# Query rotation split into single operations with later stores, and output weights loaded in four spaced casts: attention and low-rank feed-forward layer on eight cores

### What does this kernel compute?

```python
# h: (8, 4096, 1024); H = 16 heads of DH = 64, of which DR = 16 are rotated; DC = 128
c_kv = h @ W_dkv + b_dkv
c_q = h @ W_dq + b_dq
k = c_kv @ W_uk + b_uk                      # 48 per head
v = c_kv @ W_uv + b_uv                      # 64 per head
q_base = c_q @ W_uq + b_uq                  # 48 per head
q_rot = rotary(c_q @ W_qr + b_qr)           # 16 per head
k_rot = rotary(h @ W_kr + b_kr)
scores = concat(q_base, q_rot) @ concat(k, k_rot).T / 8
out = softmax(scores) @ v
x = layernorm(h + out @ W_o + b_o)
w = int4_round_trip(kernel)                 # scale = max|kernel| / 7
x = layernorm(x + x @ w + bias + (x @ a) @ b)
```

### What was edited?

The rotation of the queries, until now five VectorE operations in one step right behind the second `qr`, becomes five steps (`rope` 0 to 4), two groups apart, so that `qp` steps 0 and 1 come between them. SyncE's two stores of the rotated part become a step of their own (`rs`), 13 groups behind the second `qr`, and the loads from DRAM into `Qsb` another (`qs`), 20 groups behind it or one group behind their `qp`, whichever is later. Secondly, GpSimd no longer casts `W_o` from DRAM to a bf16 copy in DRAM in two transfers before tile 0 and then loads that copy; it casts quarters of `W_o` straight into `wbuf` at groups 12, 26, 40 and 54 of tile 0, and SyncE writes each quarter from there to the copy 12 groups later (`wos`). The copy is read, as before, for tiles 1 and on.

```diff
--- before.py
+++ after.py
@@ -281,6 +281,7 @@
     def at(tile, t, st):
         events.append((tile * 256 + t, len(events), st))
 
+    when_q7 = 4
     for T in range(NQT):
 
 
@@ -289,7 +290,7 @@
         tail, more = T > 0, nx < NQT
         seq = []
         if tail:
-            seq.append((4, ("qp", T, 7)))
+            seq.append((when_q7, ("qp", T, 7)))
             for sub in range(4):
                 for half in range(2):
                     for i in range(4):
@@ -323,7 +324,13 @@
             t += 2.8
         if more:
             at(T, 70.0, ("ql", nx))
-            at(T, when["qr", nx, 1] + 1, ("rope", nx))
+            e = when["qr", nx, 1]
+            for k in range(5):
+                at(T, e + 1 + 2 * k, ("rope", nx, k))
+            at(T, e + 13, ("rs", nx))
+            for p in range(7):
+                at(T, max(when["qp", nx, p] + 1, e + 20), ("qs", nx, p))
+            at(nx, when_q7 + 1, ("qs", nx, 7))
         if tail:
             ap_t = []
             for ph, kind, i in ((1, "o", 3), (2, "f", 4)):
@@ -343,7 +350,8 @@
         at(0, (16 + 7 * (j - 2) if j < 10 else 96 + 10 * (j - 10)) + 2 if j >= 2 else 0.5, ("wl", j))
     at(0, 82, ("ws", 0))
     for c in range(4):
-        at(0, 1.0, ("wo", -1, c))
+        at(0, 12 + 14 * c, ("wo", -1, c))
+        at(0, 24 + 14 * c, ("wos", c))
     events.sort()
     bg_at = {}
     misc_no = {}
@@ -420,18 +428,18 @@
                                  ).then_inc(sem["ld_tabq"], 16)
                     sp.dma_start(out=sin_sb[:, :], in_=dr["sinT"][:, tau:tau + 512]
                                  ).then_inc(sem["ld_tabq"], 16)
-                if st[0] == "rope":
+                if st[0] == "rs":
                     sp.wait_ge(sem["ev_misc"], misc_no["qr", qt, 1] + 1)
                     sp.dma_start(out=rotq_scr[128:256, 512 * par:512 * (par + 1)],
                                  in_=qrc[:, :]).then_inc(sem["st_rqc"], 16)
                     sp.wait_ge(sem["rope_q"], 5 * qt + 5)
                     sp.dma_start(out=rotq_scr[0:128, 512 * par:512 * (par + 1)],
                                  in_=qra[:, :]).then_inc(sem["st_rqa"], 16)
-                if st[0] == "qp":
+                if st[0] == "qs":
                     p = st[2]
                     sp.wait_ge(sem["st_rqc"], 16 * (qt + 1))
                     sp.wait_ge(sem["st_rqa"], 16 * (qt + 1))
-                    sp.wait_ge(sem["ev_misc"], misc_no[st] + 1)
+                    sp.wait_ge(sem["ev_misc"], misc_no["qp", qt, p] + 1)
                     for r0, hh in ((48, 2 * p), (112, 2 * p + 1)):
                         src = rotq_scr[:, 512 * par:512 * (par + 1)].rearrange(
                             "(b j s) c -> b j s c", b=2, j=8)[:, :, hh:hh + 1, :].rearrange(
@@ -473,16 +481,16 @@
                 if s == 0:
                     q_step(("ql", 0))
                 if s == 3:
-                    q_step(("rope", 0))
+                    q_step(("rs", 0))
                 if s >= 4:
 
                     for p in range(NP):
                         if q0_at[2 + p][0] == s - 1 or (s == 4 and q0_at[2 + p][0] < s - 1):
-                            q_step(("qp", 0, p))
+                            q_step(("qs", 0, p))
             rot_load(NSP - 1)
             for p in range(NP):
                 if q0_at[2 + p][0] >= NSP - 1 or NSP == 4:
-                    q_step(("qp", 0, p))
+                    q_step(("qs", 0, p))
 
             def ep_step(P, k):
                 if k == 5:
@@ -526,6 +534,12 @@
                     else:
                         sp.dma_start(out=out_d[512 * qt + 128 * sub:512 * qt + 128 * (sub + 1), :],
                                      in_=Xt(n)).then_inc(st_out[n % 2], 16)
+                if st[0] == "wos":
+
+                    c = st[1]
+                    sp.wait_ge(ld_wo[c], 16)
+                    sp.dma_start(out=wo_p[:, 2048 * c:2048 * (c + 1)],
+                                 in_=wbuf[:, 2048 * c:2048 * (c + 1)]).then_inc(sem["st_wo"], 16)
                 if st[0] == "wl":
                     j = st[1]
                     if j >= 10:
@@ -553,7 +567,7 @@
                 for P, k in ep_at.get(g, ()):
                     ep_step(P, k)
                 for st in bg_at.get(g, ()):
-                    if st[0] in ("ql", "qp", "rope"):
+                    if st[0] in ("ql", "qs", "rs"):
                         q_step(st)
                     else:
                         tail_step(st)
@@ -619,11 +633,6 @@
 
             for par in range(2):
                 gp.wait_ge(ld_krot[par], 16 * NSP)
-            for half in range(2):
-                gp.dma_start(
-                    out=wo_p[:, 4096 * half:4096 * (half + 1)].rearrange("p (j k) -> p j k", k=1024),
-                    in_=dr["W_o"][512 * half:512 * (half + 1), :].rearrange("(j p) k -> p j k", p=128)
-                ).then_inc(sem["st_wo"], 16)
 
             gp.wait_ge(sem["rope_k"], 5 * NSP)
             gp.dma_start(out=bo_sb[:, :], in_=dr["b_o"].partition_broadcast(128)
@@ -664,15 +673,19 @@
                 if st[0] == "wo":
                     qt, c = st[1:]
                     if qt < 0:
-                        gp.wait_ge(sem["st_wo"], 32)
                         gp.wait_ge(sem["mm_cq"], NSP)
+                        gp.dma_start(
+                            out=wbuf[:, 2048 * c:2048 * (c + 1)].rearrange("p (j k) -> p j k", k=1024),
+                            in_=dr["W_o"][256 * c:256 * (c + 1), :].rearrange("(j p) k -> p j k", p=128)
+                        ).then_inc(ld_wo[c], 16)
                     else:
                         gp.wait_ge(sem["mm_misc"], misc_no["f", qt, 3, 1, 4] + 1)
-                    gp.dma_start(out=wbuf[:, 2048 * c:2048 * (c + 1)],
-                                 in_=wo_p[:, 2048 * c:2048 * (c + 1)]).then_inc(ld_wo[c], 16)
+                        gp.dma_start(out=wbuf[:, 2048 * c:2048 * (c + 1)],
+                                     in_=wo_p[:, 2048 * c:2048 * (c + 1)]).then_inc(ld_wo[c], 16)
                 if st[0] == "wf":
                     qt, c = st[1:]
                     gp.wait_ge(sem["st_wf"], 128)
+                    gp.wait_ge(sem["st_wo"], 64)
                     gp.wait_ge(sem["mm_misc"], misc_no["o", qt, 3, 1, 3] + 1)
                     gp.dma_start(out=wbuf[:, 2048 * c:2048 * (c + 1)],
                                  in_=wf_p[:, 2048 * c:2048 * (c + 1)]).then_inc(ld_wf[c], 16)
@@ -1068,13 +1081,24 @@
                     dve.tensor_scalar((qrc if blk else qra)[:, :], bank(7 if qt else 1), bqr_sb[:, blk:blk + 1],
                                       None, op0=ALU.add).then_inc(sem["ev_misc"], 1)
                 if st[0] == "rope":
-                    dve.wait_ge(sem["ld_tabq"], 32 * (qt + 1))
-                    dve.wait_ge(sem["ev_misc"], misc_no["qr", qt, 0] + 1)
-                    if qt:
-                        dve.wait_ge(sem["rope_q"], 5 * qt)
-                    rot_swap(qra[:, :], qrs[:, :], "rope_q")
-                    rot_mult(qra[:, :], qrs[:, :], cos_sb[:, :], sin_sb[:, :], "rope_q", 5 * qt)
-                    rot_add(qra[:, :], qrs[:, :], "rope_q", 5 * qt)
+                    k = st[2]
+                    if k == 0:
+                        dve.wait_ge(sem["ld_tabq"], 32 * (qt + 1))
+                        dve.wait_ge(sem["ev_misc"], misc_no["qr", qt, 0] + 1)
+                        if qt:
+                            dve.wait_ge(sem["rope_q"], 5 * qt)
+                        dve.tensor_copy(qrs[0:64, :], qra[64:128, :]).then_inc(sem["rope_q"], 1)
+                    if k == 1:
+                        dve.tensor_copy(qrs[64:128, :], qra[0:64, :]).then_inc(sem["rope_q"], 1)
+                    if k == 2:
+                        dve.wait_ge(sem["rope_q"], 5 * qt + 2)
+                        dve.tensor_tensor(qra[:, :], qra[:, :], cos_sb[:, :], op=ALU.mult
+                                          ).then_inc(sem["rope_q"], 1)
+                    if k == 3:
+                        dve.tensor_tensor(qrs[:, :], qrs[:, :], sin_sb[:, :], op=ALU.mult
+                                          ).then_inc(sem["rope_q"], 1)
+                    if k == 4:
+                        rot_add(qra[:, :], qrs[:, :], "rope_q", 5 * qt)
                 if st[0] == "qp":
                     p = st[2]
                     dve.wait_ge(sem["mm_misc"], misc_no[st] + 1)
@@ -1114,7 +1138,8 @@
                     if s < NSP and k == 5:
                         rot_add(a, krs, "rope_k", n0)
                     if s == q0_at[1][0] and k == 7:
-                        q_step(("rope", 0))
+                        for i in range(5):
+                            q_step(("rope", 0, i))
 
             def ep_step(P, k):
                 qt, p = P // NP, P % NP
```

### Where does the old version spend its time?

How to read it: one execution, slowest core, us unless ns; L and a number is a source line. 1 busy time by engine, 2 the same in 40 slices (tenths; PEclk the granted TensorE clock), 3 DMA queues, 4 the chain that set the end, 5 groups by cost and what they waited for, 6 DMA issues and landing times.

```text
span 2157.0 us, 61016 instructions; the slowest of 8 cores (2140.2 to 2157.0 us)
## 1 busy us (share of the span) xinstructions
PE 1938.3 (90%) x22544; PEld 708.4 (33%) x22544; DVE 602.7 (28%) x1084; ACT 2016.5 (93%) x2177; POOL 256.6 (12%) x303
## 2 busy tenths in 40 slices
PE   5977888989999999998999999999999999999976
PEld 2422333333333333333333333333333333333323
DVE  2731411232223322222222322323222322322224
ACT  2689999989999999998999999999999999999973
POOL 2000000110011110110111100211111100211021
PEclk9999999999999999999999999999999999999998
DMA  9772300121122211221121211312121311323121
GB/s 166 164 148 80 107 23 27 51 92 43 36 83 67 87 45 53 71 71 69 41 93 50 99 36 36 103 54 81 45 92 48 102 31 41 102 85 118 41 70 39
DMA packets 78681, 155.69 MB, mean 72 GB/s; under 512 B 16192, under 2 KB 46912, under 8 KB 78400
## 3 DMA queue, kind: packets, MB, share of 16 engines
q1 hardware_dynamic: 64672, 106.86, 15.5%
q0 software_dynamic: 13728, 44.93, 8.7%
HBM read 109.75 MB, written 40.76 MB: 70 GB/s over the span
## 4 chain that ended last, share of the span: by engine, by line
ACT 69%; issue 16%; PE 6%; DMA 3%; DVE 2%; ACTq 2%; SPq 1%; POOL 0%; DVEq 0%; POOLq 0%
ACT Psb L1004 69%; ACTq L998 2%; DMA wbuf<-hG 1%; DMA rbc<-rec 1%; SPq L495 1%; PE PS L742 1%; PE PS L916 1%; PE PS L858 1%; PE PS L944 1%; DMA osb<-hG 1%; PE PS L729 1%; PE PS L879 1%; PE PS L774 1%; PE PS L769 1%; PE PS L754 1%
## 5 line engine op out<-in xcount | busy, mean ns | idle before, releaser
L1004 ACT ACTIVATE Psb<-PS 128x1024 bf16<-128x1024 f32 x2048 | 1933.9, 1025 | 34.8 <-PE PS L858 22.5
L858 PE MATMUL PS<-Qsb,Ksb 64*128 64x512 bf16 x4096 | 804.0, 387 | 149.4 <-ACT Psb L1004 138.5
L879 PE MATMUL PS<-Psb,Vsb 128*32 128x512 bf16 x8192 | 634.1, 386 | 0.5 <-ACT Psb L1004 0.5
L858 PEld LDWEIGHTS PS<-Qsb,Ksb 64*128 64x128 bf16 x4096 | 212.9, 93 | 702.5 <-issue 696.4
L889 PE MATMUL PS<-Psb,ones_sb 128*32 128x256 bf16 x8192 | 404.1, 274 | 3.5 <-issue 3.5
L889 PEld LDWEIGHTS PS<-Psb,ones_sb 128*32 128x32 bf16 x8192 | 221.7, 97 | 224.2 <-issue 8.1
L1154 DVE TENSOR_TENSOR X<-PS,X 128x512 f32<-128x512 f32 x112 | 77.5, 692 | 625.5 <-PE PS L835 330.0
L879 PEld LDWEIGHTS PS<-Psb,Vsb 128*32 128x32 bf16 x8192 | 127.9, 94 | 236.5 <-issue 236.5
L831 PE MATMUL PS<-wbuf,osb 128*128 128x512 bf16 x448 | 135.6, 384 | 0.0
L802 PE MATMUL PS<-wbuf,osb 128*128 128x512 bf16 x448 | 135.6, 384 | 0.0
L1126 DVE COPY rec<-PS 128x256 f32<-128x256 f32 x64 | 27.1, 423 | 344.9 <-PE PS L889 344.9
(11 more groups left out here) (111 smaller groups left out, 690.8 us busy)
## 6 DMA issues: line engine op xcount, KB each, us to landing
wbuf<-wo_p POOLq DMA_DIRECT2D x32, 512.0 KB, 7.0
rbc<-rec SPq DMA_DIRECT2D x512, 32.0 KB, 1.8
X<-h SPq DMA_DIRECT2D x28, 512.0 KB, 3.9
x_scr<-X SPq DMA_DIRECT2D x28, 512.0 KB, 2.6
X<-x_scr SPq DMA_DIRECT2D x28, 512.0 KB, 3.4
wbuf<-wf_p POOLq DMA_DIRECT2D x28, 512.0 KB, 6.9
out<-X SPq DMA_DIRECT2D x28, 512.0 KB, 2.6
X<-W_ffn SPq DMA_DIRECT2D x16, 512.0 KB, 4.4
```

The lines of the kernel that those rows point to most:

```text
L858: m = pe.matmul(PS[:, b0 + 512 * hh:b0 + 512 * (hh + 1)], Ksb[rows, k0:k0 + 128], Qsb[rows, 512 * p:512 * (p + 1)], tile_position=(64 * hh ...
L879: pe.matmul(PS[32 * j:32 * (j + 1), b0:b0 + 512], Vsb[:, v0:v0 + 32], Psb[:, p0 + 512 * (j // 2):p0 + 512 * (j // 2 + 1)], start=first and ...
L1004: act.activation(Psb[:, 1024 * (g % 4):1024 * (g % 4 + 1)], PS[:, 1024 * (g % 2):1024 * (g % 2 + 1)], AF.Exp, scale=0.125).then_inc(sem["e ...
```

### How long did it take before?

| what | value |
|---|---|
| time, median of 3 runs (lowest to highest) | 2160.74 us (2158.69 to 2166.31) |
| the profiled execution: its own time | 2158.53 us |
| its span, core 6, the slowest | 2157.0 us |
| spans of the 8 cores | 2140.2 to 2157.0 us |
| busy: TensorE / ScalarE / VectorE / GpSimd | 90% / 93% / 28% / 12% |
| mean granted TensorE clock, core 6 | 0.985 of full |
| chain of waits: exponentials of L1004 | 69% of the span |
| chain of waits: issue (waits that the profile doesn't name) | 16% |
| TensorE busy in products, scores / values / row sums | 804.0 / 634.1 / 404.1 us |

### What did the forecast say?

The prediction took ScalarE's exponentials to bound the kernel, so only gaps before them could be won: 2160.7 us less 10 for the rotation and 1 for the output weights, about 2150 us, between 2143 and 2159.

### Did it help?

The kernel now needs 0.53% less time.

| | before | after |
|---|---|---|
| time, median (lowest to highest) | 2160.74 us (2158.69 to 2170.78, 7 runs) | 2152.59 us (2145.63 to 2216.62, 7 runs) |
| ratio after to before | | 0.9947, 95% interval 0.9926 to 0.9968 |
| profiled execution: time, span of the slowest core | 2158.53 us, 2157.0 us (core 6) | 2154.94 us, 2153.4 us (core 4) |
| spans of the 8 cores | 2140.2 to 2157.0 us | 2136.8 to 2153.4 us |
| TensorE busy / ScalarE busy | 90% / 93% | 87% / 94% |

The ratios of this document leave out runs in which one die's cores stood at a clearly lower granted clock, as in the one of 2216.62 us (four cores at 0.93), though the median above counts it. The kernel is faster by 0.53%, 11.5 us of 2160.7; the median of the six other runs after is 2150.4 us.

What follows compares the result with a forecast made beforehand.

Steps and rivals of the forecast that it cites:

- What bounds the main stage: Main stage: ScalarE's exponentials set the end; only 34.8 us idle, 22.5 of them waiting for a score product, can be won.
- How the rotation costs time: Rotation after tile 0: VectorE's five-operation block delays emptying the bank, TensorE stands 1.88 us, ScalarE idles 1.98 and 1.19 us.
- How much of it: Rotation, tiles 1 to 6: 3 x 3.2 + 3 x 0.5, 11 us, 10 counted won; one operation at most delays an emptying.
- The gaps said to stay: At the rotation: gaps from the normalisation waiting for its transfer stay; no size given.
- The output weights: Tile 0: spacing the loads may save the 2.38 us gap at 144 us on cores having it, 1 us in the mean.
- The way to the other side: Tile 0: SyncE's waits hold back transfers, VectorE is late to the first rotated queries, two or three 2.38 us gaps, 2168 us.

Runs made afterwards that it cites:

- the two profiled kernels with the block: The kernel before (2160.74 us), and that kernel with only the output weights' part of the change: ratio 0.9978.
- the four with the split: Whole change 0.9947; rotation's part alone on the kernel before 0.9980; whole change with group 140's normalisation ten groups later 0.9947; whole change with weight loads really spaced 0.9957.

### Why the prediction came out right in the time and wrong in its parts

The forecast was 2150 us, 2143 to 2159; measured were 2152.59 us (2150.4 us without the longest of the seven runs), and by the ratio 0.53% less where 0.50% had been forecast. The gain has two sources, and the larger is that VectorE, when it comes late to the rotation, now has less work ahead of the next emptying. With the rotation's part alone the slowest core took 0.20% less (ratio 0.9980, 0.9957 to 1.0003), with the output weights' part alone 0.22% less (0.9978, 0.9964 to 0.9992); in the mean of the eight cores that was 5.5 and 2.7 us less. The forecast had put 10 of its 11 us on the first and 1 us on the second. Both terms were mis-sized in opposite directions, and that the sum came out is luck.

**What bounds the main stage: right.** The exponentials on ScalarE set the end, and only the gaps before them can be won. Adding up these gaps over the cores, they fall from 17.5 us per core before to 12.5 us with the change, and the mean time from first to last exponential falls from 1956.5 to 1951.2 us. In these two profiled executions the first exponential started 4.1 us later after the change, so their spans show only 1.3 us of it in the mean of the cores; one profile each can't tell whether that is chance.

**How the rotation costs time: right only behind a wait.** The forecast said that VectorE's five operations in one block hold back the emptying of the one bank that TensorE's background products share, so that the next scores come late. In a core that meets the place in the same state before and after, TensorE's wait falls from 2.37 to 1.09 us and ScalarE's from 2.04 to 0.77 us. But the block alone holds back nothing that shows. Where VectorE had waited less than 0.7 us for the reciprocals ahead of it, ScalarE's gap with the block was 0.2 us in the mean of 29 passes (a pass is one core in one tile); where it had waited 1.6 to 3 us, the gap was 2.9 us, and 0.6 us with the split.

**How much of it: the failed step.** The forecast took the gap of one core in one tile, 3.2 us, as the rotation's own, apart from the gaps of the normalisation's wait, which it said would stay. It multiplied it by three tiles, added 0.5 us for each of three more, and counted 10 of 11 us as won, because one operation at most would stand ahead of an emptying. In that very tile VectorE had stood 2.31 us for the reciprocals right ahead of the rotation: the gap belonged to both. The gaps of tiles 1 to 6 are 12.5 and 13.4 us per core in the two profiled kernels with the block, and 8.2, 9.1, 9.0 and 7.0 us in the four with the split: 12.9 less 8.3, 4.6 us. That is less than half of 10.

The 11 us themselves were near: behind the 115th and 116th exponential of a tile, where the forecast had seen its gaps, stand 9.1 and 9.9 us per core with the block, though here too one core's gap was taken for all (in tile 2 the eight cores had 0.2 to 3.8 us at both places, 2.5 in the mean) and the last three tiles had more than was counted. Of this the split leaves 3.4 us in the mean. The split leaves two operations ahead of the emptying, copies of 0.29 and 1.02 us, and not one; with all five moved as one block behind the first three emptyings the remaining 0.77 us gap was gone too, and the ratio was 0.9927. And the gaps two exponentials earlier, which come from VectorE's wait itself, rose from 3.5 to 4.9 us, as VectorE happened to wait longer in these profiles; why is open.

**The gaps said to stay: right that they stay, wrong in their weight.** The forecast named in half a sentence that gaps from the normalisation waiting for its transfer stay. At group 108 of each tile VectorE waits for the spread reciprocals, which are on their way while GpSimd has just started 2 MB of feed-forward weights, and behind it in VectorE's order stands the emptying of the second rotated product. With only this normalisation put ten groups later the gaps of tiles 1 to 3 fell from 7.5 to 0.6 us and the ratio from 0.9947 to 0.9898 (0.9865 to 0.9932). So this wait, untouched by the change, was worth 0.4 to 0.5%, about as much as the whole change. With it gone the split's two copies, still ahead of the emptying, cost nothing either. Whether the move alone, with the rotation left as the block it was, would have won all of this was not run; the passes without a wait suggest it. Why the reciprocals come late is open as well: GpSimd starts the same 2 MB in tiles 4 to 6, where VectorE waits 0.8 us in the mean before the change, against 3.2 us in tiles 1 to 3.

**The output weights: the second mis-sized term.** 1 us in the mean was forecast; measured were 2.7 us in the mean of the cores and about 5 us in the slowest (0.22% of 2161 us, interval 0.08 to 0.36%). The argument, that a gap of 2.38 us stands inside the time of the cast from DRAM to DRAM, isn't borne out: with the rotation's part alone the cast is unchanged, and yet the first 50 exponentials of tile 0 had 0.5 us of gaps per core where before had 2.0. One profile each can't tell chance from cause there. Nor is the gain in the spacing: the four loads were issued within 2.85 us, since nothing but its own waits paces GpSimd, and really spaced, 13 us apart, they gave a ratio of 0.9957, within the interval of the whole change. What is left is that the weights are cast straight into their buffer instead of going by DRAM; where in the span that pays stays open, since the gaps of the profiled run with this part alone sum to 17.0 us against 17.5 before, and the first exponential starts no earlier.

**The way to the other side: did not happen.** The forecast's worst case was that SyncE, waiting for the quarters of the output weights in tile 0, would hold back other transfers and make VectorE late at the first rotated queries. In tile 0 after the change no core has a gap over 0.25 us there.

### What carries over to other kernels?

Where one buffer is handed back and forth between two engines, look at everything that stands in program order between two of its emptyings, and at waits first: here five operations that only compute cost nothing until an operation ahead of them waited for a transfer, and moving that one a few steps won as much as the whole change. Before calling a gap the work of what stands right in front of it, look at how late the engine came to it, and find a pass where it came in time. Take a gap's size from all cores, not from the slowest, before multiplying it. A step's place in the program paces only an engine that has a wait of its own there; read the issue times before believing in a spacing.

### What did the runs show of the hardware?

The second copy of the rotation (64x512 bf16) takes 1.02 us where GpSimd is in the middle of a cast and 0.29 us where it isn't, as with the rotation put 20 groups later; its twin right before it takes 0.29 us. In core 0 after the change it runs from 470.08 to 471.10 us, and GpSimd's cast from 469.93 to 470.96 us. The Trainium skill, page "SBUF — State Buffer", section "Who interferes with whom", says that a VectorE copy in a mode that uses both of its pairs of ports shares one pair with GpSimd as an exclusive lock, whoever comes first blocking the other for the whole instruction. The trace agrees: the copy ends 0.14 us behind the cast, and each of the 96 slowed copies of the traces before and after ends 0.14 to 0.15 us behind one. So 0.7 us of the 1.3 us that the split left in front of the emptying were, as an estimate from 1.02 less 0.29, waiting for GpSimd.

A long gap was followed by a lower clock and somewhat more gaps. In core 4 after the change TensorE stood 3.73 us at the normalisation; behind it the granted clock was 0.68 and then 0.50, the 1.2 GHz level, and the pairs of score products took 0.61 us instead of 0.39, with more gaps of 0.85, 0.41 and 0.43 us before ScalarE. Windows of core 4; columns are stretch, its length, busy time and instructions of each engine, granted clock, DMA share and GB/s:

```profile
476.00:483.00 7.00, 3.12 (x41) 1.17 (x41) 1.52 (x3) 4.74 (x6) 0.46 (x1) 1.00 0.79 256
483.00:485.00 2.00, 1.71 (x20) 0.66 (x21) 1.91 (x4) 1.02 (x1) 1.04 (x1) 0.68 0.29 117
485.00:487.00 2.00, 1.70 (x11) 0.34 (x13) 1.42 (x3) 1.02 (x1) 0.00 (x0) 0.50 0.36 145
```

In core 0, where TensorE stood 1.42 us at the same place, the granted clock stayed at 1.00, and the gaps that followed were 0.77 and 0.34 us. So most of the 1.7 us behind the long gap would have come at the full clock too. A gap of 1.9 to 5.1 us behind the 90th or the 100th exponential of tile 0 stands in six of eight cores after the change, and in some cores of every other kernel of this study; no experiment went for it, and its cause is open.
